# Step 3 of an attention unit: feed-forward matmuls ahead of both sets of value matmuls

## The edit

In tiles two to four (`tt >= 1`) the value matmuls of pair 0 are issued behind the feed-forward matmuls of step 3. In tile one the order stays. The set of instructions is the same.

```diff
                 pe_qk(t, u, p)
                 if p == 1 and u >= 1:
                     pe_pv(t, G - 2)
-                if p == 3:
+                if p == 3 and tt == 0:
                     pe_pv(t, G - 3)
...
                     for i in range(ffn_upto(sg - 1), ffn_upto(sg)):
                         pe_f(t, i)
+                if p == 3 and tt >= 1:
+                    pe_pv(t, G - 3)
                 if G >= 2 and p not in (1, 2):
                     pe_pv(t, G - 2)
```

## The computation

```python
# x: (4, 4096, 4096); H = 32 heads, KV = 8, D = 128
xn = layernorm(x)
q, k = rope(xn @ wq + bq), rope(xn @ wk + bk)
v = xn @ wv + bv                      # k, v repeated 4 times over the heads
scores = einsum('bqhd,bkhd->bhqk', q, k) / sqrt(D)
x = x + einsum('bhqk,bkhd->bqhd', softmax(scores), v)
xn2 = layernorm(x)
b = xn2.reshape(8, 2048, 4096)        # one LoRA gate per half sequence
x = x + xn2 @ kernel + bias + lora(b, A_eff, B_eff) + lora(b, A_shared, B_shared)
```

## The kernel as it stood

| what | value |
|---|---|
| median time of three runs | 5296.53 us |
| time of the profiled execution | 4910.08 us |
| its span, slowest core | 4907.9 us |
| TensorE matmul busy | 4605.6 us (94%) |
| ScalarE busy | 2605.0 us (53%) |
| VectorE busy | 1200.3 us (24%) |
| granted clock of the slowest core | 0.989 |

### Profiler output for the unedited kernel

One profiled execution on the slowest core, in us unless ns is written; L12 is line 12 of the kernel. 1 busy time (PEld: TensorE's weight loads), 2 busy tenths in 40 slices (PEclk: granted clock), 3 DMA queues, 4 the chain that ended last, 5 costly groups with the idle time before them and its releaser, 6 DMA issues.

```text
span 4907.9 us, 88288 instructions; the slowest of 8 cores (4875.3 to 4907.9 us)
## 1 busy us (share of the span) xinstructions
PE 4605.6 (94%) x33525; PEld 2626.6 (54%) x34112; DVE 1200.3 (24%) x2320; ACT 2605.0 (53%) x2481; POOL 167.0 (3%) x238
## 2 busy tenths in 40 slices
PE   1898999799999999999989999999999999999898
PEld 0443444345555555555556666666666666666544
DVE  2554453012333333333330000030000120000210
ACT  1222221003444444444487888888888888888400
POOL 0000000000000000000000000000000000000011
PEclk9999999899999999999999999999999999999999
DMA  9688986844555555545387687754443544443655
GB/s 210 178 204 193 207 203 138 225 110 107 120 127 129 129 126 121 130 120 131 96 217 154 145 177 163 181 163 124 114 125 107 165 133 104 127 115 105 181 141 132
DMA packets 475412, 721.16 MB, mean 147 GB/s; under 512 B 175931, under 2 KB 358203, under 8 KB 447163
## 3 DMA queue, kind: packets, MB, share of 16 engines
q1 hardware_dynamic: 423405, 593.16, 42.3%
q0 software_dynamic: 33696, 117.46, 16.2%
q10 hardware_dynamic: 17904, 4.86, 0.6%
HBM read 607.22 MB, written 164.77 MB: 157 GB/s over the span
## 4 chain that ended last, share of the span: by engine, by line
PE 82%; DMA 7%; SPq 4%; DVE 3%; issue 2%; ACT 2%; ACTq 0%; DVEq 0%; POOL 0%; POOLq 0%
PE pO L359 19%; PE pF L322 18%; PE st L344 17%; PE pF L420 17%; PE st L284 4%; PE st L309 4%; SPq L915 4%; DMA xh<-x_full 3%; PE st L297 2%; DMA x1c<-out 1%; DVE stat L618 1%; DMA v_d<-osv 1%; DMA bf_sb<-bff 1%; PE pF L427 1%; DMA ring<-xn 1%
## 5 line engine op out<-in xcount | busy, mean ns | idle before, releaser
L552 ACT ACTIVATE PT<-st,shift_b 128x1024 bf16<-128x1024 f32 x2048 | 2262.7, 1113 | 875.3 <-PE st L344 873.4
L359 PEld LDWEIGHTS pO<-vb,PT 128*128 128x128 bf16 x16384 | 1094.7, 97 | 510.8 <-issue 51.0
L359 PE MATMUL pO<-vb,PT 128*128 128x129 bf16 x16384 | 1266.0, 220 | 11.9 <-DVE xs L779 0.7
L344 PE MATMUL st<-qb,kb 128*128 128x512 bf16 x3760 | 1146.4, 379 | 42.6 <-ACT PT L552 23.9
L420 PE MATMUL pF<-Wf,xn2T 128*128 128x512 bf16 x3890 | 1086.8, 379 | 10.0 <-DVE fo L788 2.5
L322 PE MATMUL pF<-slot,Wq 128*128 128x512 bf16 x4096 | 1035.8, 379 | 0.0
L420 PEld LDWEIGHTS pF<-Wf,xn2T 128*128 128x128 bf16 x4096 | 392.0, 98 | 444.0 <-issue 8.5
L322 PEld LDWEIGHTS pF<-slot,Wq 128*128 128x128 bf16 x4096 | 380.2, 98 | 366.6
L788 DVE COPY fo<-pF 128x512 f32<-128x512 f32 x128 | 88.5, 692 | 1698.6 <-PE pF L427 1698.6
L284 PE MATMUL st<-ring,Wk 128*128 128x512 bf16 x2048 | 456.4, 384 | 34.2 <-ACT kraw L503 28.8
L344 PEld LDWEIGHTS st<-qb,kb 128*128 128x128 bf16 x4096 | 340.8, 98 | 194.5 <-issue 33.0
(11 more groups left out here) (61 smaller groups left out, 1444.7 us busy)
## 6 DMA issues: line engine op xcount, KB each, us to landing
Wf<-wfb_d SPq DMA_DIRECT2D x192, 512.0 KB, 5.6
xh<-x_full SPq DMA_DIRECT2D x60, 1024.0 KB, 10.1
vb<-v_d SPq DMA_DIRECT2D x32, 1040.0 KB, 9.3
xnT_d<-ring SPq DMA_DIRECT2D x16, 2048.0 KB, 14.8
Wq<-wq POOLq DMA_DIRECT2D x32, 1024.0 KB, 9.5
slot<-xnT_d SPq DMA_DIRECT2D x16, 2048.0 KB, 20.3
tab<-cs_q SPq DMA_DIRECT2D x128, 256.0 KB, 3.8
tab<-ss_q SPq DMA_DIRECT2D x128, 256.0 KB, 4.4
```

The source lines that it names most:

```text
L344: mm = t.matmul(st[p % 2][:, c * 512:(c + 1) * 512], keys[:, (2 * p + c) * 128:(2 * p + c + 1) * 128], qb[u % 2][:], start=True, stop=True)
L359: mm = t.matmul(pOt[b][:, 0:129], PT[G % NPT][:, c * 512 + b * 128:c * 512 + b * 128 + 128], vb[kk % 2][:, 2 * p + c, 0:129], start=(p == ...
L552: s.activation(PT[G % NPT][:], st[p % 2][:], AF.Exp, scale=1.0 / math.sqrt(128.0), bias=shift_b[:, 0:1]).then_inc(s_exp, 1)
```

## Expected

The prediction took TensorE to set the pace in tiles two to four. Filled holes, 96 x 0.24 = 23 us, plus 2 us for fewer switches gave 5272 us, 0.5% less; range 4970 to 5300 us.

## Measured

About level: a run takes 0.37% less time than it did.

The changed kernel takes 0.9963 of the time before (95% interval 0.9946 to 0.998): 0.37% less, or 18 us of the 4910.08 us of the profiled execution before (10 to 27 us by the interval).

What follows compares the result with a forecast made beforehand.

Steps and rivals of the forecast that it cites:

- That TensorE sets the pace: Tiles two to four: TensorE's matmuls busy 589 of every 600 us, 1.32 us per step; ScalarE waits about 0.2 us.
- The size of the hole, 0.24 us: Step 3 of each unit: scores to first value matmul take 0.67 us instead of 0.43, so TensorE loses 0.24 us.
- That the hole would be filled in full: Step 3: moved feed-forward matmuls run from 3009.50 to 3009.93, past pO's release; both sets of value matmuls follow without wait.
- That pair 0 may finish later: Step 3: pair 0 finishes about 0.2 us later, harmless since ScalarE waits for scores and has a 0.76 us hole at step 4.
- The count of units, 96: Tiles two to four: the 0.24 us hole taken for all 96 units, 96 x 0.24 = 23 us gained.
- The term for one switch fewer, 2 us: Step 3: one switch out of value matmuls fewer per unit, 0.02 us each by the starts, 2 us in all.
- The feared loss: Step 3: sixteen value matmuls in a row expose their weight loads; each unit loses 0.3 us more than gained, about 5325 us.

## Afterwards

### Why the prediction was right, and where a term was off

**The main cause.** The change moves feed-forward matmuls into a wait of TensorE for VectorE, and so takes 20.7 us off. In tiles two to four TensorE was paced by its own matmuls but for one short hole in most units (a unit is one tile and one head, in 16 steps). In step 3 its value matmuls of pair 0 write the accumulator `pO` that VectorE was still reading for the unit before, and the feed-forward matmuls, which need nothing of it, stood behind them in the queue. Put ahead, they run during the wait. The stretch from the scores of step 3 to those of step 4 fell from 2.01 to 1.77 us, the regular unit from 21.55 to 21.32 us, and tiles two to four by 20.7 us. The proof is a kernel that kept the old order and shortened VectorE's read of `pO` from 1.13 to 0.35 us, by leaving out three of its four blocks: its regular unit also took 21.32 us.

The Trainium skill, "TensorE: Matmul & The Clock Gate", section "Step-by-step: what each phase is for", says that TensorE pulls weight loads ahead but keeps matmuls in program order. The traces agree: ready feed-forward matmuls didn't pass the waiting value matmuls before the change (0.67 us from scores to value matmuls), and even with the read made 0.53 us longer they stayed behind them (value matmuls at 3637.30, feed-forward matmuls at 3637.76), while a value weight load that had nothing to wait for started 0.21 us ahead of its matmul, beneath the one before (2992.51 to 2992.72).

**That TensorE sets the pace.** Right, and more so than the 589 us of matmuls in 600 that the prediction read: that trace lacks matmul records, and a core of the same execution whose trace lacks none has 595 us.

**The size of the hole, 0.24 us.** Right: 0.23 us were gained per regular unit. The prediction took it from the starts of matmuls (0.67 less 0.43 us), not from the weight load's idle time of 0.54 us, of which more than half lay beneath running score matmuls and could not be gained.

**That the hole would be filled in full.** Right. VectorE's read ends at 2992.39 and the first value weight load comes at 2992.51, so hardly anything is left of the lead on that load, while the matmul itself is 0.2 us later. With VectorE's read made 0.53 us longer, the changed kernel lost 0.32 us per unit and the old order 0.52. With only one of the two feed-forward matmuls put ahead of the value matmuls, the unit took 21.34 us: one of 0.215 us fills nearly all of the hole.

**That pair 0 may finish later.** Right. Its value matmuls now start 0.86 us behind the scores of step 3 instead of 0.67 (2991.86 to 2992.72), and ScalarE waited for no value matmul; it did more work in the same time.

**The count of units, 96.** Too high. The prediction read 48.6 us in 94 waits of the value weight loads, between 2300 and 4500 us, as one hole in each of 94 of the 96 units. Listed one by one, 78 of these waits are of about 0.54 us; the last four units, behind 4500 us, make it 82. Three more, of 0.71 to 0.73 us, are in units where VectorE's read came later, such as this one:

```profile
2686.40 0.47 PEld L359 LDWEIGHTS pO<-vb,PT 128*128 128x128 bf16 x8 [0.71 <-issue]
```

There the hole was 0.41 to 0.43 us, and it went as well. The rest of the 94 are other, mostly shorter idles, and after the change 5.3 us in 17 waits are still there. So 85 units gained: 82 x 0.24 and 3 x 0.42 are 21 us, and 20.7 us were measured. The other eleven are of two kinds. In the first three units of tile two there are no feed-forward matmuls in step 3 yet. Two of them show their idle of 0.60 us after the change as before:

```profile
2462.29 0.93 PEld L359 LDWEIGHTS pO<-vb,PT 128*128 128x128 bf16 x16 [0.60 <-issue]
...
2479.30 0.93 PEld L359 LDWEIGHTS pO<-vb,PT 128*128 128x128 bf16 x16 [0.61 <-issue]
```

In the eight units beside the second layer norm the value matmuls followed 0.43 us behind the scores of step 3 before the change too (0.51 us in two of the eight on that core), a hole of 0.08 us at most. In one of them the timeline before the change shows why:

```profile
3224.30 1.13 DVE L779 SCALAR_TENSOR_TENSOR xs<-pO,rl,xs 128x128 f32<-128x128 f32 x4 [0.17 <-DVE rl L775]
...
3226.66 0.59 PE L344 MATMUL st<-qb,kb 128*128 128x512 bf16 x2 [1.11 <-ACT PT L552]
```

The read ends at 3225.43, the scores start at 3226.66 after 1.11 us of waiting for an exponential, and the value matmuls follow 0.43 us behind (3227.09) without a hole: ScalarE was late, and VectorE had finished 1.2 us before the scores started. That unit took 28.62 us before and after.

**The term for one switch fewer, 2 us.** Wrong. It came from differences of 0.02 us between starts. The sixteen value matmuls take 0.91 us (2992.72 to 2993.63); as two sets of eight they took 0.45 and 0.46. The kernel that kept the old order, with its switch, and lost the wait by the shortened read was no slower than the changed one (21.32 us both). The term is nil as far as a unit time alike to 0.01 us shows. With the count of units it accounts for most of what lies between the 25 us forecast and the 20.7 us measured.

**The feared loss.** The prediction saw sixteen weight loads in a row as the strongest danger, 0.3 us per unit. They start every 0.057 us, as in sets of eight; nothing of the loss was seen.

**What stands against the forecast time.** 0.5% less was forecast and 0.37% less measured (0.2 to 0.54%). That the median of 5021.81 us lies in the range of 4970 to 5300 us is luck and no support for the mechanism: it is 275 us below the median before, and the change is worth 18 to 21 of them. The range was made wide for the spread between executions, 290 us in three.

### What to carry to other kernels

On an engine that runs its queue in order, look for the same small hole repeating once per round of a reused accumulator, and put work that is ready and independent of it between the last ready instruction and the waiting one; one filler as long as the wait is nearly enough. Size the gain by the distance between starts of the pacing engine's work, compared with the same pair where nothing waits, and count the rounds that really have the hole one by one instead of dividing a total. When the gain is some tenths of a per cent, judge it by the length of one regular round in the trace.

### What the runs showed of the hardware that was not expected

- A wait may go by another name. Before the change, between 2300 and 4500 us, the profile named nobody ("issue") for the 48.6 us that value weight loads sat idle, though in 81 of the 94 waits TensorE was waiting for VectorE. It named VectorE only on the matmul behind the load, and only in 3 waits, 0.7 us in all, since in most units that matmul was idle for a mere 0.08 us (3009.66 to 3009.74). With the read made 0.53 us longer it named VectorE in 83 waits of the value matmuls, 0.59 us in the one shown, and still "issue" on the loads.
- The end of VectorE's read to the first weight load took 0.11 us in each of three kernels: the one before (3009.60 to 3009.71), and those with the longer read in the old order (3637.16 to 3637.27) and in the new one (3615.61 to 3615.72).
- The Trainium skill, "Perfetto Trace Analysis", section "Summary: the profiler window per engine type", says that the time a semaphore takes to travel lies outside the profiled windows. Those 0.11 us between VectorE's end and TensorE's start agree with that, though they don't show what they consist of.
- A weight load that was waited for is followed by its matmul after 0.03 us (3009.71 to 3009.74), one in a full queue after 0.21 us (2992.51 to 2992.72). So a load that is held up by less than the difference, about 0.18 us, should cost nothing. The runs agree: with the read made 0.53 us longer, the kernel with the feed-forward matmuls ahead lost 0.32 us per unit and the one with them behind 0.52 us.
